# Row numbers packed with the gather ids, lookup ids as one run, four more warm-up multiplications, and dummy multiplications ahead of four gather waits

**Trace summary.** The page is one execution under the profiler, slowest core; times in us unless marked ns, Lnnn a source line. Parts: engine busy times, 40 slices in busy tenths (PEclk is TensorE's granted clock), DMA queues, the critical chain, the costliest instruction groups (busy, mean ns, idle before and its releaser), DMA issues.

```text
span 239.6 us, 4760 instructions
## 1 busy us (share of the span) xinstructions
PE 223.6 (93%) x1564; PEld 132.3 (55%) x1564; DVE 159.9 (67%) x148; ACT 130.5 (54%) x951; POOL 115.4 (48%) x126
## 2 busy tenths in 40 slices
PE   7497699999999999998999999999999999899896
PEld 7265445656554655464465475674556454554583
DVE  0713827767789878995976726456797789798020
ACT  2002000107794879885678547556797659995021
POOL 5777777777777777777777777500000000000000
PEclk9899979999999999999999999999999999999999
DMA  6814923134599635352625413320211220000000
GB/s 174 309 24 129 328 64 119 28 109 119 123 345 351 206 70 166 115 149 80 197 86 148 118 27 112 113 92 0 88 31 62 88 90 1 0 3 0 0 3 0
DMA packets 11001, 25.55 MB, mean 107 GB/s; under 512 B 3297, under 2 KB 3937, under 8 KB 10850
## 3 DMA queue, kind: packets, MB, share of 16 engines
q1 hardware_dynamic: 6706, 20.26, 24.3%
q0 software_dynamic: 3840, 3.94, 8.1%
q10 hardware_dynamic: 432, 1.05, 1.5%
HBM read 25.24 MB, written 0.00 MB: 105 GB/s over the span
## 4 chain that ended last, share of the span: by engine, by line
PE 82%; POOL 6%; issue 5%; DMA 4%; DVE 1%; ACT 1%; DVEq 0%
PE ps L638 36%; PE ps L653 19%; PE ps L631 12%; POOL emb L421 6%; PE ps L603 4%; PE ps L662 4%; PE ps L704 3%; DMA emb<-in_tbl,ids_sb 3%; PE ps L712 3%; DVE prod L515 1%; PE ps L720 1%; DMA ids_sb<-in_ids 1%; PE ps L701 1%; ACT et L440 0%; PE ps L614 0%
## 5 line engine op out<-in xcount | busy, mean ns | idle before, releaser
L515 DVE TENSOR_TENSOR prod<-ps,et 128x1024 f32<-128x1024 f32 x98 | 115.5, 1217 | 48.4 <-PE ps L638 46.5
L421 POOL DMA_INDIRECT emb<-in_tbl,ids_sb x120 | 114.7, 956 | 37.8 <-issue 36.3
L453 ACT ACTIVATE row_prod<-row_prod 128x64 f32<-128x64 f32 x448 | 107.1, 244 | 0.4 <-DVE row_prod L505 0.4
L638 PE MATMUL ps<-et,kw 64*128 64x256 f32 x784 | 101.4, 391 | 4.6 <-issue 2.1
L638 PEld LDWEIGHTS ps<-et,kw 64*128 64x128 f32 x784 | 74.8, 188 | 34.5 <-issue 30.4
L453 ACT ACTIVATION_READ_ACCUMULATOR row_prod<-row_prod 128x1 f32 x448 | 85.1, 190 | 0.0
L653 PE MATMUL ps<-prod,sel 128*32 128x512 f32 x392 | 48.0, 605 | 0.0
L505 DVE TENSOR_TENSOR row_prod<-ps,emb 128x1024 f32<-128x1024 f32 x30 | 36.5, 1217 | 8.5 <-PE ps L631 8.5
L440 ACT ACTIVATE et<-ps 128x256 f32<-128x256 f32 x30 | 11.5, 382 | 55.0 <-PE ps L603 55.0
L631 PE MATMUL ps<-kw,et 64*128 64x512 f32 x120 | 32.1, 611 | 0.0
L653 PEld LDWEIGHTS ps<-prod,sel 128*32 128x32 f32 x392 | 10.2, 110 | 23.8 <-issue 17.7
(11 more groups left out here) (34 smaller groups left out, 53.9 us busy)
## 6 DMA issues: line engine op xcount, KB each, us to landing
kw<-in_k_chunks SPq DMA_DIRECT2D x32, 512.0 KB, 3.4
emb<-in_tbl,ids_sb POOLq DMA_INDIRECT x120, 2.5
w_sb<-in_w_t SPq DMA_DIRECT2D x1, 1280.0 KB
w_sb<-in_w SPq DMA_DIRECT2D x2, 512.0 KB
pij<-in_ids_t ACTq DMA_DIRECT2D x1, 512.0 KB, 6.0
emb<-in_lookup_tables SPq DMA_DIRECT2D x1, 512.0 KB, 6.2
emb<-in_lookup_tables ACTq DMA_DIRECT2D x1, 512.0 KB, 8.4
w1d_raw<-in_w_dense SPq DMA_DIRECT2D x1, 256.0 KB
```

The costliest lines, as they stand in the source:

```text
L421: pool.indirect_dma_start(emb[:, bt, (2 * c + x) * D:(2 * c + x + 1) * D], None, tables[f], bass.IndirectOffsetOnAxis(ids_sb[:, f, bt:bt + ...
L453: last = nc.scalar.activation(pairs, pairs, ACT.Copy, accum_out=row_sums[:, h * HBT + STEPS[h][i][4], row:row + 1])
L515: nc.vector.tensor_tensor(prod[:, a % PROD_SLOTS, :, :].rearrange("p j (g b) -> p j g b", b=HB), t.rearrange("p j (g b) -> p j g b", b=HB) ...
L638: last = nc.tensor.matmul(t[:, jj, x * HB:(x + 1) * HB], kw[own, (own_at + x) * P:(own_at + x + 1) * P], et[own, right, cols(h)], start=Tr ...
```

**Timings so far.**

| what | value |
|---|---|
| time, median of 3 runs | 239.61 us (239.11 to 239.76) |
| profiled execution, its own time | 241.61 us |
| its span in the profile | 239.6 us |
| mean granted TensorE clock | 0.986 |
| TensorE busy | 223.6 us (93%) |
| VectorE busy | 159.9 us (67%) |
| ScalarE busy | 130.5 us (54%) |
| GpSimd busy | 115.4 us (48%) |
| chain that ended last | TensorE 82%, GpSimd 6%, issue 5%, DMA 4% |

**Reference program.**

```python
e = jnp.stack([tbl_0[ids[:, 0]], ..., tbl_31[ids[:, 31]]], axis=1)      # 512 x 32 x 64
rows, cols = np.triu_indices(32, k=1)                                    # 496 pairs
p, q = e[:, rows, :], e[:, cols, :]
pij = jnp.einsum('bpe,dpe,bpd->bp', p, kernel, q)                        # kernel 64 x 496 x 64
z = pij @ W.T + b                                                        # 256 columns
h = jnp.concatenate([z, dense_ctx], axis=1)                              # 272 columns
h = jnp.maximum(h @ W_top1 + b_top1, 0.0)
h = jnp.maximum(h @ W_top2 + b_top2, 0.0)
y = h @ W_top3
```

**Change tried.** The row numbers, formerly a DMA of their own ahead of the lookup ids on ScalarE's queue, become eight more columns of the gathers' ids, which SyncE loads; VectorE waits for these ids in place of the row numbers. The lookup ids, four runs of 256, become one run of 1024, broadcast to all partitions. The warm-up has 14 multiplications in place of 10. In the first half, 6, 6, 4 and 6 dummy multiplications (128x128 by 128x128, into the bank of the transpositions) stand ahead of the waits for the gathers of couples 2, 3, 4 and 6, behind the wait for that bank.

```diff
-WARM_UPS = 10
+WARM_UPS = 14
+
+KEEP_BUSY = {2: 6, 3: 6, 4: 4, 6: 6}
...
-        ids_sb = sb("ids_sb", [P, FIELDS, BT], I32)
+        ids_and_rows = sb("ids_and_rows", [P, FIELDS * BT + LOOKUP_BLOCKS], I32)
...
-        row_of = sb("row_of", [P, LOOKUP_BLOCKS])
...
+        ids_sb = ids_and_rows[:, 0:FIELDS * BT].rearrange("p (f b) -> p f b", b=BT)
+        row_of = ids_and_rows[:, FIELDS * BT:].bitcast(F32)
...
-            sp.dma_start(ids_sb[:, :, :], ids).then_inc(ids_loaded, 16)
+            sp.dma_start(ids_and_rows[:, :], ids).then_inc(ids_loaded, 16)
...
-            act.dma_start(row_of[:, :], row_numbers).then_inc(row_of_loaded, 16)
-            act.dma_start(ids_all, ids_t.unsqueeze(0).broadcast_to([P, 2 * LOOKED_UP, HB])
+            act.dma_start(ids_all.rearrange("p f b -> p (f b)"), ids_t.broadcast_to([P, 2 * LOOKED_UP * HB])
                           ).then_inc(lookup_ids_loaded, 16)
...
             dve.wait_ge(lookup_ids_loaded, 16)
-            dve.wait_ge(row_of_loaded, 16)
+            dve.wait_ge(ids_loaded, 16)
...
             def transpose_couple(h, c):
                 u = TP_USES.index(("couple", h, c))
+                if u:
+
+                    pe.wait_ge(tp_taken, u)
+                for _ in range(KEEP_BUSY.get(c, 0) if h == 0 else 0):
+                    nc.tensor.matmul(ps[:, TP, 0:P], ident[:, :], ident[:, :], start=True, stop=True)
                 pe.wait_ge(gathered[h][c], 16 * 2 * HBT)
-                if u:
-
-                    pe.wait_ge(tp_taken, u)
                 for b in range(HBT):
...
-        "ids_t": a["ids"][:HB, list(FIELD_ORDER[:2 * LOOKED_UP])].T,
-        "row_numbers": _np.arange(P * LOOKUP_BLOCKS, dtype=_np.float32).reshape(P, LOOKUP_BLOCKS),
+        "ids_t": a["ids"][:HB, list(FIELD_ORDER[:2 * LOOKED_UP])].T.reshape(1, -1),
...
-        "ids": a["ids"].reshape(BT, P, FIELDS).transpose(1, 2, 0),
+        "ids": _np.concatenate([a["ids"].reshape(BT, P, FIELDS).transpose(1, 2, 0).reshape(P, -1), rows.view(_np.int32)],
+                               axis=1),
```

More of the change, by code:

```diff
@@ L277, in slot_pairs, with build @@
     return rows
-def build(nc, ids, ids_t, row_numbers, lookup_tables, tables, k_chunks, w_t, b_pair, w1, w1_dense, b1, w2, b2, w3, dense_t, out):
+def build(nc, ids, ids_t, lookup_tables, tables, k_chunks, w_t, b_pair, w1, w1_dense, b1, w2, b2, w3, dense_t, out):
     with ExitStack() as ctx:
@@ L336, in build @@
         chunk_loaded = [sem(f"chunk_loaded{c}") for c in range(CHUNK_SLOTS)]
-        row_of_loaded = sem("row_of_loaded")
         lookup_ids_loaded = sem("lookup_ids_loaded")
@@ L597, in transpose_couple @@
                 u = TP_USES.index(("couple", h, c))
-                pe.wait_ge(gathered[h][c], 16 * 2 * HBT)
                 if u:
                     pe.wait_ge(tp_taken, u)
+                for _ in range(KEEP_BUSY.get(c, 0) if h == 0 else 0):
+                    nc.tensor.matmul(ps[:, TP, 0:P], ident[:, :], ident[:, :], start=True, stop=True)
+                pe.wait_ge(gathered[h][c], 16 * 2 * HBT)
                 for b in range(HBT):
@@ L734 @@
     w = w[:, _np.array([slot_pairs(h) for h in range(HALVES)])]
+    rows = _np.arange(P * LOOKUP_BLOCKS, dtype=_np.float32).reshape(P, LOOKUP_BLOCKS)
     def table_blocks(t):
```

**Estimate beforehand.** TensorE hardly idles from about 30 us; the start is limited by the lookup and couple 5's gather. +5.0 - 1.5 - 0.4 - 1.8 - 1.5 = -0.2 us gave 239.4 us, range 236.5 to 244.0.

**Outcome.** The kernel now needs 1.5% more time.

The changed kernel took 242.63 us (median of 4 runs, 242.50 to 244.58) against 239.69 us before: ratio 1.0147, with a 95% interval of 1.0094 to 1.0201. It is slower.

The account below looks back on a forecast made before the run.

Parts of the forecast that it names:

- Dummies, +5.0 us: At couples 2, 3, 4 and 6: 22 dummies on TensorE's path, estimated 0.23 us each, add 5.0 us.
- the rival by which each costs 0.46 us: Strongest way to slower: dummies cost 0.46 us even at full clock, adding 5 us more, 244.4 us; slower overall 0.38.
- Couple 5's wait of 1.8 us, filled: At couple 5's gather: the dummies ahead fill TensorE's wait of 1.77 us, giving back 1.8 us.
- 1.5 us of low clock behind it, given back: Behind couple 5: the clock of 0.57 over 4 us cost about 1.5 us, returned if TensorE no longer idles.
- Lookup, -1.5 us and -0.4 us: At the lookup: a held clock saves 1.5 us over 60 passes; the second table lands about 0.4 us earlier.
- Gathers, not in the sum: At the gathers of the first half: the sum held no term for the new loads delaying them.
- The way to faster: A lookup ending earlier still: the first step releases chunk loads sharing DMA engines with couple 5's gather; 237 us; faster overall 0.40.

Follow-up runs that it names:

- the second execution of before: The kernel before, unedited, run again and traced because its profiled execution was slow: 239.29 us for the traced run, 239.68 us median of 8.

**Why the prediction was wrong.**

The forecast was 239.4 us, no change that can be measured; the kernel takes 242.6. The main cause is the dummies: 5.3 us of TensorE's time, put where an execution of the kernel before at about its median time loses only 0.5 us to a gather. With the dummies and the longer warm-up added alone the kernel took 243.4 us against 239.5 us of before beside it, and its trace shows 1.44, 1.44, 1.00 and 1.44 us of dummies on the path and no gather wait left.

- **Dummies, +5.0 us.** Right: 5.3 us, 0.24 us each against the estimate of 0.23. They run at twice the pace of the warm-ups of before, so the rival by which each costs 0.46 us did not happen.
- **Couple 5's wait of 1.8 us, filled, and 1.5 us of low clock behind it, given back.** This is the step that failed. Both were read from one profiled execution, which took 241.61 us, above the 239.11 to 239.76 us of the timed runs. In an execution of 239.29 us the wait was 0.51 us, and the eight passes behind it took 1.13 us in place of 2.08, which is the full pace. Of 3.3 us credited, 0.5 were there: 2.8 us, most of the miss. A bound that needs no trace of the kernel before agrees: with the dummies and the longer warm-up alone the time rose by 3.9 us, so 5.3 us of dummies brought back at most about 1.4 us in all, the lookup's gain included. The gap between the profiled execution's own time and the median was on the page, and such a gap has to lie in some stage.
- **Lookup, -1.5 us and -0.4 us.** Right in kind, small in size: -2.55 us against the second execution of before. The passes ran at the full pace, 64 in 7.13 us, and the table came earlier (9.1 us against 9.8). The way there was not the one forecast. The warm-up was to run to 8 us, into the first one-hot; it ended at 6.6, TensorE then idled 2.58 us for the table, and the pace held all the same. It needs both parts: with the longer warm-up alone the lookup waited 1.55 us for its table and 60 passes took 8.10 us; with the load changes alone TensorE idled 2.53 us and 64 passes took 8.81.
- **Gathers, not in the sum.** The prediction gave the new loads no effect on the gathers, which started at 3.0 us. The ids landed 5.5 us after issue in place of 2.0, and GpSimd began at 6.5 us. With the load changes alone (10 warm-ups, no dummies) the kernel took 242.5 us: in its trace couple 4 waited 3.70 us, and the 16 passes behind it ran in 3.78 us in place of 2.00, at a granted clock of 0.50. In the full change the dummies ahead of couple 4 cover most of this; what is left is 0.8 us of waits at couples 9 and 10.
- **The way to faster**, an earlier lookup that clears the chunk loads from couple 5's gather: the lookup was 2.55 us earlier, of which the dummies at couple 2 left 1.1 at the first step (the chunk loads behind it were issued at 20.3 us against 21.4) and those at couple 3 left nothing at the second. With the gathers 3.5 us late beside it, this way was not tried.

By terms: 2.8 us from the two that were not there, +0.8 for the gathers, +0.6 for the dummies with the rest of couple 4's wait, -0.65 for the lookup make about 3.5 us. With the -0.2 forecast that is the 3.3 us by which the two traces differ at couple 10; the medians differ by 2.9.

The causes overlap. Built up from the kernel before (239.5 us), the load changes alone give 242.5 us, the four more warm-ups bring that to 240.7, and the dummies to 242.6. The other way round, dummies and warm-ups give 243.4, and the load changes then take 0.8 off. So taking the dummies out of the change gives back 1.9 of its 2.9 us, and taking the load changes out gives back none. With the late gathers the dummies cost 1.9 us and not 5.3, as part of them stands where TensorE would have waited for couple 4 (the wait is in both traces of the new loads without dummies; each is of its kernel's longest run, so its size in a median run is not shown). So the dummies repair a wait that the load change made, and cost more than the wait that stood there before.

Why the ids came late is shown by one swap. In the kernel before, with the row numbers' 4 KB load issued behind the lookup ids instead of ahead of them and nothing else changed, the ids took 5.2 us to land in place of 2.0, and the kernel 241.9 us against 239.3 beside it. Issued at the same time on another queue, 512 KB of lookup ids land at the same moment as the 64 KB of ids (5.0 and 5.2 us). The Trainium skill, "DMA: Bandwidth & Descriptors", section "Queues, rings and completion order", says that each DMA engine takes turns between the queues that have work, a packet at a time. That fits the packet records here: 4 KB of row numbers, 64 KB of ids and 512 KB of lookup ids go as 128 data packets each, so that beside the row numbers all the ids' packets started within 0.5 us, and beside the lookup ids they took 3.2 us, with 102 packets of 4096 bytes in between. Whether the small load helped by taking its turns first or by putting off the issue of the large one by 0.42 us (0.74 to 1.16 us) was not separated.

Open: what makes some executions of the unedited kernel meet the 1.8 us wait at couple 5 and others 0.5 us. Of the two traces, the one whose chunk loads went out earlier (21.0 us against 21.4) waited longer; two traces do not show a cause. A kernel with the old order of loads and a table that lands earlier was not tried.

**What to carry to other kernels.**

Before a wait is priced from a profile, compare the profiled execution's own time with the median; where it is an outlier, the wait may be what makes it one, and filling it gains little in the typical run. Filler work on the limiting engine costs its full length at every place that does not wait, so put it only where the typical execution idles. A small load that looks like clutter ahead of a large one can be what lets another queue's urgent load through.

**What the runs showed of the hardware.**

A dummy, two passes of 128 columns, cost 0.24 us, a warm-up in the kernel before 0.46: there 20 passes took 4.63 us, while the 28 of the changed kernel took 5.04, so that eight more passes added 0.4 us and the pace rose on the way. The granted clock column reads 1.00 throughout, but the first profile of before holds no clock record ahead of 6.2 us. The lookup shows the same. Windows from 12 to 13 us (length; busy time and instructions of TensorE, its weight loads, VectorE, ScalarE and GpSimd; granted clock, DMA share, GB/s; a pass that straddles a border is counted in both windows), of the kernel before in its profiled execution, then in its second one, then of the changed kernel:

```profile
12.00:13.00 1.00, 1.00 (x8) 0.68 (x6) 0.61 (x1) 0.00 (x0) 0.69 (x2) 0.50 0.13 33
```

```profile
12.00:13.00 1.00, 1.00 (x8) 0.68 (x6) 0.15 (x1) 0.00 (x0) 0.70 (x2) 1.00 0.00 0
```

```profile
12.00:13.00 1.00, 1.00 (x12) 0.83 (x10) 0.00 (x0) 0.00 (x0) 0.69 (x2) 1.00 0.17 29
```

The second has the pace of the first, whose column says 0.50, under a column that says 1.00; only the third runs at full pace. The trace of the second execution holds no clock record at all, and the column then reads 1.00. So where records are missing, as in the first microseconds, the pace of the passes, not that column, tells the level, and a mean granted clock of 1.0 does not say that nothing ran slowly: this lookup took 8.91 us for 60 passes. The Trainium skill, "TensorE: Matmul & The Clock Gate", section "Seeing it yourself", warns that such clock records are unreliable on this chip; the missing records here agree, and where there are records, as in the first and third window, the pace agrees with them.
